# Filler matmuls in TensorE's pauses and an earlier issue of the last weight quarter, in a two-stage transformer kernel

## What was changed

`keep_busy` issues bf16 matmuls of 128 x 512 whose result nobody reads, into PSUM banks that are not in use at that time; `busy_first` the same with 128 x 128 float32 blocks of a small constant tile. They stand at the head (before the constants arrive), in stage A's setup, in its first group and its two unscored groups, around the border of the stages, at the start of layer 0, and in the last part ahead of the last feed-forward. Many stand behind a wait on a semaphore of another engine, so that they are spread over the pause. Each is ahead of the next real matmul in TensorE's order. Apart from this, the sync engine issues the fourth weight quarter of the next layer before, no longer behind, the last tile's row shifts and moves of v (behind the same wait on `w_lo_out[0]`).

```diff
--- before.py
+++ after.py
@@ -420,6 +420,10 @@
                         sp.wait_ge(ffn_stored, (l + 1) * BATCH - 1)
                         for c in W_PARTS[:3]:
                             load_qkv(l + 1, c)
+                    if k == tiles - 1 and not last:
+
+                        sp.wait_ge(w_lo_out[0], l + 2)
+                        load_qkv(l + 1, 3)
                     if t == 3 and not (first and k < NT):
                         shift_rows(l * BATCH + k // NT - 1)
 
@@ -430,10 +434,6 @@
                     sp.dma_start(v_odd[WIN:P, t, :], v_even[0:P - WIN, t, :]).then_inc(v_moved[t], 16)
                     if t:
                         sp.dma_start(v_odd[0:WIN, t, :], v_even[P - WIN:P, t - 1, :]).then_inc(v_moved[t], 16)
-                    if k == tiles - 1 and not last:
-
-                        sp.wait_ge(w_lo_out[0], l + 2)
-                        load_qkv(l + 1, 3)
                     if k == 2 and not first:
 
                         sp.wait_ge(wo_ps, l * BATCH)
@@ -1411,10 +1411,27 @@
 
         @block.tensor
         def _(pe):
+            idle_rows = ssq_pair[:].rearrange("p s h k -> p (s h k)")
+
+            def busy_first(n):
+                for _ in range(n):
+                    pe.matmul(score_ps[:, 1, 0:P], idle_rows, idle_rows, start=True, stop=True)
+
+            pe.wait_ge(floor_set, 1)
+            busy_first(14)
+            pe.wait_ge(x_in, 16)
+            busy_first(5)
+            pe.wait_ge(a_eps, 1)
+            busy_first(4)
             pe.wait_ge(const_in, 16 * N_CONST)
             pe.wait_ge(setup_dve, SETUP_DVE)
             pe.wait_ge(setup_pool, SETUP_POOL)
 
+
+            def keep_busy(there, n=1):
+
+                for _ in range(n):
+                    pe.matmul(there, ident_bf[:], window_mask[:, 0].rearrange("p g k -> p (g k)"), start=True, stop=True)
 
             def turn_input(b):
                 if not isinstance(b, int) or b:
@@ -1547,6 +1564,10 @@
                         turned_scores(G - 2, (s - 2) % GROUPS, u + UNITS // 2)
                     if u >= UNITS // 2 and before:
                         turned_scores(G - 1, (s - 1) % GROUPS, u - UNITS // 2)
+                    if not scored:
+                        keep_busy(op_ps)
+                    elif isinstance(G, int) and G == 0:
+                        keep_busy(tr_ps[:, 1, :])
                     if u == 3 and before:
                         turn_maxima(G - 1, (s - 1) % GROUPS)
                     if u in (2, 6, 10) and before2:
@@ -1575,8 +1596,18 @@
             turn_input(0)
             for t in range(NT):
                 project_a(0, t, t % 2)
+            for t in range(NT):
+                pe.wait_ge(a_rotated, t + 1)
+                keep_busy(score_ps[:, 1, :], 2)
+            for n in range(2 * NT):
+                pe.wait_ge(a_roped, n + 1)
+                keep_busy(score_ps[:, 1, :])
+            for n in range(N_SPLIT):
+                pe.wait_ge(a_split, n + 1)
+                keep_busy(score_ps[:, 1, :], 2)
             for k in range(OPS):
                 turn_operand(0, 0, k, k % 2)
+                keep_busy(score_ps[:, 1, :])
             sequence_a(0, first=True)
             with pe.Fori(1, BATCH - 1) as b:
                 sequence_a(b)
@@ -1585,8 +1616,11 @@
                 pass
             for u in group(ALL_GROUPS + 1, 1, scored=False, ops=False, before=False):
                 pass
+            keep_busy(op_ps, 3)
             turn_y(BATCH - 1)
+            keep_busy(op_ps, 3)
             project_y(BATCH - 1)
+            keep_busy(op_ps, 3)
 
 
             def turn_x(it):
@@ -1793,6 +1827,10 @@
                         ffn_linear(f, 0)
                     if s == 3 and not first:
                         ffn_out(f, 2)
+                    if first and s == 0:
+                        for ready_out, count in ((max_out, 1), (sub_out, 1), (max_out, 2), (sub_out, 2)):
+                            pe.wait_ge(ready_out, count)
+                            keep_busy(ffn_ps[:, 0, :], 5)
                     if not (last and s >= NT - 3):
                         project(it + (s + 3) // NT, (s + 3) % NT, 1, 0)
                     if s == 3 and not first:
@@ -1802,12 +1840,19 @@
 
             turn_x(0)
 
+            for ready_out, count in ((a_pstats, NT * BATCH), (a_peps, BATCH), (a_pnormed, NT * BATCH - NT + 1), (a_pnormed, NT * BATCH), (a_added, BATCH)):
+                pe.wait_ge(ready_out, count)
+                keep_busy(op_ps, 4)
             pe.wait_ge(a_proj_out, BATCH)
             for s in range(2):
+                keep_busy(score_ps[:, 1, :], 4 * s)
                 for c in range(3):
                     for e in range(2):
                         project(0, s, c, e)
             pe.wait_ge(setup_b, SETUP_B)
+            keep_busy(score_ps[:, 1, :], 6)
+            pe.wait_ge(rope_out, 1)
+            keep_busy(score_ps[:, 1, :], 4)
             project(0, 2, 0, 0)
             turn_rows(0, 0, 0, False)
             project(0, 2, 0, 1)
@@ -1827,6 +1872,10 @@
                 values(g, LAST, NT - 1, j)
             for t in range(NT):
                 multiply_wo(LAST, t)
+            for ready_out, count in ((xmid_out, LAST + 1), (xmid_out, LAST + 2), (f_shift_in, 16 * 3 * (LAST + 1)),
+                                     (f_meanvar, NT * (LAST + 1)), (f_normed, NT * LAST + 1)):
+                pe.wait_ge(ready_out, count)
+                keep_busy(score_ps[:, 1, :], 9 if ready_out is xmid_out and count == LAST + 2 else 4)
             ffn_turn_normed(LAST)
             pe.wait_ge(f_nT_out, LAST + 1)
             pe.wait_ge(ffn_in, DEPTH * 16 * N_FFN)
```

## The computation

```python
x = x + layernorm(attn(layernorm(x)))        # stage A: softmax(q k^T / sqrt(8)) v, causal, 16 heads of 8
y = layernorm(x)
for i in range(6):                           # stage B
    y = attn_layer(shift_tokens(y), Wqkv[i], q_scale[i], k_scale[i], Wo[i]) + y
    y = ffn_layer(shift_tokens(y), g[i], b[i], W1[i], b1[i], W2[i], b2[i]) + y
return x + layernorm(y)

def attn_layer(x, Wqkv, qs, ks, Wo):
    q, k, v = split(x @ Wqkv, 3)             # each 512 x 1024
    q, k = rotary(l2norm(q) * qs), rotary(l2norm(k) * ks)
    return softmax(8 * q k^T over a window of 32 back) v @ Wo
def ffn_layer(x, g, b, W1, b1, W2, b2):
    a, gate = split(layernorm(x, g, b) @ W1 + b1, 2)
    return a * gelu(gate) @ W2 + b2
```

## The kernel as it stood

| | |
|---|---|
| time before, median of 3 runs | 1982.9 us (1979.94 to 1985.08) |
| the profiled execution's own time | 1982.63 us |
| its span, mean granted TensorE clock | 1980.8 us, 0.97 |
| PE busy | 1829.8 us (92%), 21376 matmuls |
| DVE busy | 1740.4 us (88%) |
| ACT busy | 1644.2 us (83%) |
| POOL busy | 1078.1 us (54%) |

### One profiled run, no edit

One profiled execution on the slowest core, in us unless ns is written; L12 is line 12 of the kernel. 1 busy time (PEld: TensorE's weight loads), 2 busy tenths in 40 slices (PEclk: granted clock), 3 DMA queues, 4 the chain that ended last, 5 costly groups with the idle time before them and its releaser, 6 DMA issues.

```text
span 1980.8 us, 56692 instructions
## 1 busy us (share of the span) xinstructions
PE 1829.8 (92%) x21376; PEld 1408.5 (71%) x21376; DVE 1740.4 (88%) x3113; ACT 1644.2 (83%) x3063; POOL 1078.1 (54%) x653
## 2 busy tenths in 40 slices
PE   5899886799989999999999899998999998999996
PEld 3455443577778777877877687777777876877775
DVE  5787765999989999989999899998999998999985
ACT  4676665789988998989899889988998898899983
POOL 3633212655575556665555665556656556655551
PEclk7999987999999999999999999999999999999998
DMA  2000001111111111111112111112111121111011
GB/s 81 2 2 2 12 23 45 36 37 37 56 53 45 50 39 39 61 42 40 52 32 75 34 47 49 39 39 68 36 49 51 31 67 34 51 44 49 23 36 46
DMA packets 38564, 81.99 MB, mean 41 GB/s; under 512 B 6936, under 2 KB 17472, under 8 KB 38336
## 3 DMA queue, kind: packets, MB, share of 16 engines
q1 hardware_dynamic: 38336, 78.75, 13.3%
HBM read 20.08 MB, written 2.10 MB: 11 GB/s over the span
## 4 chain that ended last, share of the span: by engine, by line
PE 50%; DVE 10%; ACT 9%; issue 9%; DMA 1%; SPq 1%; DVEq 0%; ACTq 0%; POOLq 0%; POOL 0%
PE ffn_ps L1693 8%; PE score_ps L1678 7%; PE turn_ps L1661 5%; PE turn_ps L1636 5%; PE proj_ps L1621 5%; PE proj_ps L1622 4%; PE proj_ps L1623 4%; PE ffn_ps L1720 3%; PE ffn_ps L1726 3%; PE turn_ps L1645 3%; DVE turned L891 2%; ACT q_diag L1268 2%; DVE probs L916 2%; DVE ready L906 1%; ACT L1349 1%
## 5 line engine op out<-in xcount | busy, mean ns | idle before, releaser
L577 POOL TENSOR_TENSOR unit<-unit,table 128x1024 f32<-128x1024 f32 x192 | 510.1, 2677 | 416.4 <-ACT squares L1234 254.4
L582 POOL TENSOR_TENSOR probs<-probs,rrow 128x512 f32<-128x512 f32 x192 | 365.1, 1902 | 208.6 <-DVE rrow L927 208.5
L1621 PE MATMUL proj_ps<-wqkv_hi,shift_lo 128*128 128x512 f32 x576 | 304.9, 529 | 17.6 <-ACT unit L1227 11.2
L906 DVE TENSOR_TENSOR ready<-turned,rnorm 128x1024 f32<-128x1024 f32 x192 | 249.5, 1318 | 40.0 <-PE turn_ps L1636 35.5
L1636 PE MATMUL turn_ps<-ident,ready 128*128 128x128 f32 x1536 | 228.5, 277 | 50.4 <-ACT q_diag L1268 43.4
L1636 PEld LDWEIGHTS turn_ps<-ident,ready 128*128 128x128 f32 x1536 | 184.1, 143 | 109.0 <-issue 79.8
L1227 ACT ACTIVATE unit<-proj_ps 128x512 f32<-128x512 f32 x384 | 230.8, 602 | 14.9 <-PE proj_ps L1623 12.6
L897 DVE TENSOR_TENSOR turned<-turned,unit 128x1024 f32<-128x1024 f32 x192 | 233.4, 1216 | 2.1 <-POOL unit L577 2.1
L1283 ACT ACTIVATE probsT<-turn_ps 64x512 f32<-64x512 f32 x384 | 227.5, 593 | 8.8 <-PE turn_ps L1645 4.2
L856 DVE TENSOR_REDUCE ssq_pair<-squares 128x16 f32<-128x1024 f32 x192 | 231.7, 1207 | 2.6 <-ACT squares L1234 2.6
L1678 PEld LDWEIGHTS score_ps<-kT,q_diag 128*64 128x64 f32 x6144 | 194.7, 138 | 52.3 <-issue 52.3
(11 more groups left out here) (178 smaller groups left out, 3938.9 us busy)
## 6 DMA issues: line engine op xcount, KB each, us to landing
v_odd<-v_even SPq DMA_DIRECT2D x96, 384.0 KB, 3.5
v_odd<-v_even SPq DMA_DIRECT2D x72, 128.0 KB, 3.4
xcur<-XB SPq DMA_DIRECT2D x23, 256.0 KB, 3.6
gelu<-in_wqkv SPq DMA_DIRECT2D x14, 256.0 KB, 3.5
wo_s<-in_wo SPq DMA_DIRECT2D x6, 512.0 KB, 3.6
gelu<-in_wqkv SPq DMA_DIRECT2D x6, 512.0 KB, 3.7
mid<-mid SPq DMA_DIRECT2D x24, 112.0 KB, 2.1
w_s<-in_w SPq DMA_DIRECT2D x6, 384.0 KB, 3.9
```

Source lines behind the costliest of these rows:

```text
L577: pool.tensor_tensor(qk_rows(s, j), qk_rows(s, j), heads(row, H), ALU.mult).then_inc(own_out, 1)
L582: pool.tensor_tensor(probs[:, j], probs[:, j], each(rrow[:, j], 2 * WIN), ALU.mult).then_inc(probs_out, 1)
L906: dve.tensor_tensor(ready[:, j], turned[:, j], each(rnorm[:, s % 2, j * H:(j + 1) * H], DH), ALU.mult).then_inc(rotary_out, 1)
L1621: pe.matmul(there, shift_lo[:, tile], high, start=True, stop=False)
```

## A guess before measuring

TensorE was taken to set the pace of the six layers. Borders 16, tail 3.3, head 4, stage border and first layer 3, less 0.5 for delaying fillers, made 26 off 1982.9: 1957 us, range 1946 to 1967.

## Measured

New time over old: 0.9904, so faster.

| | before | changed |
|---|---|---|
| median | 1981.4 us (4 runs, 1979.9 to 1985.1) | 1964.0 us (4 runs, 1958.7 to 1967.4) |
| ratio to before | | 0.9904, 95% interval 0.9884 to 0.9924 |
| span of the profiled execution | 1980.8 us | 1965.6 us |
| mean granted TensorE clock | 0.970 | 0.987 |

What follows compares the result with a forecast made beforehand.

Steps and rivals of the forecast that it cites:

- the weight load at the five layer borders: Five layer borders: issuing the fourth weight quarter earlier saves 3.2 us each, between 2.6 and 3.8, 16 us in all.
- The tail: Ten us after 1960: fillers restore full clock from 0.54, saving 3.8 us, net 3.3 after delayed transposes.
- The stage border and the first layer's start: Unscored groups at the stage border and first layer's start: shorter half-clock stretches, together estimated to give 3 us.
- The head: Kernel start, 20 to 40 us at clock 0.50: fillers save 4 of roughly 30 us spent at half clock.
- The strongest way to the other side: Whole kernel: extra matmuls delay work, clock falls anyway, border waits move to another engine; gains swallowed, time 1986 us.

## Afterwards

### Why the prediction was right, and where a term of it was mis-sized

The forecast was 1957 us (1946 to 1967), 26 us less than before; measured were 1964 us, 17 less (19 by the ratio). The direction and the larger source of the gain were argued rightly. The sum was 7 us off, three of its four gains came out at other sizes, and the range of 21 us covered that.

- **The main cause: the weight load at the five layer borders, argued rightly.** The prediction read that the fourth weight quarter was issued 6.5 us later than its buffer allowed, behind waits that had nothing to do with it, and that ScalarE stood 18.8 us for it. With the earlier issue alone and no filler the kernel went from 1982.5 to 1972.4 us (8 us by the ratio). ScalarE's waits were gone, and five stretches over a border fell from 357.0 to 344.5 us. In the changed kernel they took 345.8. The fillers alone brought 5.7 us.
- **The term that was mis-sized: 16 us for the borders, where 11.2 were found (12.5 with the load alone).** The prediction took VectorE's gap of 2.6 us for a floor and ScalarE's wait of 3.8 for about the ceiling, so 3.2 for each border. Found were 2.7, 1.9, 0.2, 3.4 and 3.0 us. It put nothing for the clock here, and named a new wait of another engine only as a way to the other side. Both came.
- **What is missing at the borders is the clock.** In the profile before, each border was followed by 3 to 7 us at a granted clock of 0.50, after TensorE's pause of 4.7 us or more. In the changed kernel that happened at three of five borders. The two without a dip took 68.3 us, two with about 3 us at half clock 69.3, and the one with about 7 us 70.6. Five stretches of 68.3 would have been 15.4 us less than before; the three dips cost 4.2 of them. That 15.4 is near the forecast's 16 is in part luck, since the five borders before had their own dips, and what those cost, which the forecast left out, is not separated here.
- **What stands ahead of the dips is a new wait for GpSimd.** TensorE's pause fell from 4.68 to 1.26 us, but 4 us later TensorE waits 2.13 us for the low part of the weights of v, which GpSimd makes behind two divisions and a root. With nearly all of that subtraction taken out, the border stretches went from 68.3 to 70.6 us down to 66.7, none had a dip of the clock in the profiled execution, and the kernel went from 1964.0 to 1951.1 us (12 us by the ratios). So the subtraction costs 1.6 us at a border without a dip. TensorE's wait was 1.1 us shorter there, and four scalings of VectorE took 1.10 us instead of 3.05; which of the two counts for how much is not shown. Putting the subtraction ahead of the root left no dips in its profiled execution either, but did not help (1967.8 us, stretches of 69.6 to 69.7). GpSimd's root then came late: VectorE stood 2.15 us for it, and TensorE, 10 us after its wait for the low part, 1.7 us for ScalarE.
- **The tail: 3.3 us forecast, 2.8 found.** Fillers between the waits ahead of the last feed-forward kept the clock at 1.00, where it had been 0.54, and the six pairs of large matmuls of its gates and linear parts kept a pace of 0.86 us a pair instead of mostly 1.7. The copy behind the transposes ahead of them began 1.91 us after VectorE's scalings began, against 1.68 before, so the fillers delayed it by 0.2 us. In two of six profiles with these fillers the clock dipped once earlier in the tail, and the tail took 66.0 and 66.1 us instead of 64.7 (before 67.6).
- **The stage border and the first layer's start: 3 us forecast.** The start of layer 0 took 115.9 us in the changed kernel and in all five further profiles with fillers there, against 117.2 before and 117.6 with the load alone: 1.3 us. From the 24th of VectorE's 32 operand copies (L696; at 209.2 us after, 206.9 before) to the end of stage A the changed kernel took 107.8 us against 111.3, so 3.5 us more there. That second number is not steady: two other executions with the same fillers needed 115.3 and 115.8 us, with 17 us at half clock from 271 and 275 us on.
- **The head: 4 us forecast, reached, and in the profiled execution lost again.** The prediction took 4 of roughly 30 us at half clock, without a row for the share. At the fifth of VectorE's operand copies (L696) the profile after was 4.0 us ahead (48.9 against 52.9), at a clock of 1.00 instead of 0.50. Then TensorE stood 2.38 us for ScalarE, which waited for GpSimd, the clock fell, and 14 us ran at 0.53. At the eighth copy the kernel was 1.3 us behind (80.4 against 79.1). Whether that dip comes differs between executions of the same TensorE program: the eighth copy came at 80.4, 77.5, 73.5 and 73.6 us in four of them. At the 24th copy these four stood at 209.2, 205.0, 201.3 and 201.2 us, and three without the head's fillers at 206.9, 208.1 and 207.1, so most of the four were still ahead there. Without the head's fillers the median was 1965.2 us, a ratio of 0.9908 against 0.9904 with them. Their worth is somewhere from nothing to about 6 us; these runs do not settle it. The forecast counted a gain at the place where it arises, and didn't ask whether it lasts.

The strongest way to the other side, that all gains are swallowed by other waits, came true in part (the 2.13 us at each border, the dips behind it, the head), and not beyond.

### What to carry to other kernels

When a load is late because its issue stands behind unrelated waits in a queue, move the issue up to the wait that frees its buffer. Then price the move by what the bottleneck engine asks for next, and from whom: follow each engine that had been let off by the old pause (here GpSimd with 2.13 us per border), not only the engine that waited. Ask too where the clock was at half behind the old pause and whether it will be behind the new one: three dips took 4.2 us here. Filler matmuls in a pause ahead of a large, exposed block of TensorE work, with nothing behind it to wait for, gave nearly what the clock says (2.8 us here, where 3.3 were forecast); in a stage where several engines take turns, look at several executions before a gain is booked, because the clock may fall at the next pause.

### What the runs showed of the hardware that was not expected

- **The same program gets different dips of the clock.** Summed over stage A (up to 316 us), profiles whose head had the same fillers spent 31, 48, 34 and 17 us at half clock, and 14 us with a few more; stage A ended between 310.6 and 320.8 us. The changed kernel's four runs spread over 8.7 us (1958.7 to 1967.4). The kernel before spread over 5.2 us in the four beside them and over 9.7 us in another fourteen (1977.6 to 1987.3), so the fillers did not make the time steadier or less steady as far as these runs show.
- **Once down, the clock stayed down under full load.** In the changed kernel, from 66 to 79 us, TensorE's row shows it busy all the time, at 0.50 throughout. In two other executions of the same TensorE program the dip nearest to that place (from 59 us) was over after about 3 us; in a third (from 60 us) it lasted 10.
- **A dip cost more behind a short pause than behind a long one.** With the load as before, the borders with 3.4 us at half clock took 70.8 to 71.3 us without fillers, and with fillers and 6.8 us at half clock 71.0 to 71.6. With the early load 0, 3.4 and 6.8 us at half clock made 68.3, 69.3 and 70.6 us.
- **GpSimd and VectorE slow each other.** GpSimd's subtraction of 128 x 512 took 1.28 us elsewhere and 2.11 and 2.27 us beside VectorE's L906, and the two operations of L906 took 3.43 us together instead of 2.36; the root of 128 x 4 took 1.95 us beside L906 and 1.01 us away from it. The Trainium skill, "SBUF — State Buffer", section "Who interferes with whom", says that a VectorE instruction with two inputs in SBUF contends with a GpSimd instruction that reads SBUF; L906 (`ready<-turned,rnorm`) has two such inputs, and by that rule the trace agrees. Four scalings of VectorE (L665, one tile input) took 3.05 us beside two such subtractions and 1.10 us where those had 8 columns instead of 512.
